# The memory layer's query products inside the lookup's block

## The diff under test

The stage `memory_queries` is gone. Its products and evictions stand in the lookup's block: first the eight heads of the first half of the tokens, then tile 0's first two pairs of heads are scored, then the products of the second half follow with pairs 2 and 3 in between. They use the two banks `out` of the lookup instead of four of their own. The ring is one tensor; `w` lies in slots 8 to 11 and `XLT` in slots 12 to 15, so that GpSimd waits for all products ahead of head 1 of tile 0. The keys load in the norm. The scatters of the old stage are sent at the head of the lookup's block, 38 instead of 42, and four more in the tables' stage.

```diff
--- before.py
+++ after.py
...
@@ -42,7 +42,7 @@
 RING = 8
 GROUP = EP // NT
 GROUPS = 4
-BY_DST = {"norm0": (0, 8), "queries": (8, 50), "norm1": (50, 58), "tables": (58, EP)}
+BY_DST = {"norm0": (0, 8), "queries": (8, 46), "norm1": (46, 54), "tables": (54, EP)}
 QUAD = 4
 GROUPED = EP // QUAD
 FOLDS = 4
...
@@ -1383,41 +1383,7 @@
 LOWS = 4
 
 
-def memory_queries(nc, c, w, bias, q, ahead, scatter):
...
-def memory_lookup(nc, c, a, q, keys):
+def memory_lookup(nc, c, a, q, keys, w, bias, rows, scatter):
 
 
 
...
@@ -1439,7 +1405,6 @@
         memory = [s.sb(f"memory{u}", [P, HEADS * TOPK], I32) for u in range(2)]
         share = [s.sb(f"share{u}", [P, HEADS, TOPK]) for u in range(2)]
         norms = s.sb("norms", [P, HEADS])
-        rows = [s.sb(f"rows{k}", [P, 2 * D]) for k in range(ROWS)]
         inner = [s.sb(f"inner{k}", [P, PART]) for k in range(ROWS // PART)]
         value = [s.sb(f"value{k}", [P, PART]) for k in range(ROWS // PART)]
         diag = [s.sb(f"diag{k}", [P, P]) for k in range(ROWS)]
...
@@ -1455,6 +1420,7 @@
         dotted, valued, spread, used, added = (s.sem(n) for n in ("dotted", "valued", "spread", "used", "added"))
         counted, kept = s.sem("counted"), s.sem("kept")
         marked = s.sem("marked")
+        projected, biased = s.sem("projected"), s.sem("biased")
         landed = c.landings.take([NT * HEADS * TOPK // ROWS] * ROWS)
         STEPS = 15
         PAIRS = HEADS // 2
...
@@ -1504,9 +1470,25 @@
                         if more and h == PAIRS + 1:
                             raise_scores(T + 1)
 
-                for p in range(PAIRS):
-                    place_queries(0, p)
+                def keep_queries(h, n):
+                    act.wait_ge(projected, n * HEADS + h + 1)
+                    act.activation(q[:, h, n * D:(n + 1) * D], out[h % 2][:], ACT.Identity, bias=bias[:, h:h + 1])\
+                        .then_inc(biased, 1)
+
+                for h in range(HEADS):
+                    keep_queries(h, 0)
+                act.wait_ge(biased, HEADS)
+                for h in range(HEADS):
+                    if h < 2:
+                        place_queries(0, h)
+                    else:
+                        keep_queries(h - 2, 1)
+                        if h < PAIRS:
+                            place_queries(0, h)
                 raise_scores(0)
+                for h in (HEADS - 2, HEADS - 1):
+                    keep_queries(h, 1)
+                act.wait_ge(biased, 2 * HEADS)
                 over_tiles(tile)
 
             @block.tensor
...
@@ -1544,20 +1526,42 @@
                         for e in counts_at(T, h):
                             count(e)
 
-                for p in range(PAIRS):
-                    score_pair(0, p)
+                def project(h, n):
+                    i = n * HEADS + h
+                    if i >= 2:
+                        pe.wait_ge(biased, i - 1)
+                    for k in range(DC):
+                        last = pe.matmul(out[h % 2][:], w[:, k, h * P:(h + 1) * P], c.XLT[:, k, n * D:(n + 1) * D],
+                                         start=k == 0, stop=k == DC - 1)
+                    last.then_inc(projected, 1)
+
+                for h in range(HEADS):
+                    project(h, 0)
+                for h in range(HEADS):
+                    if h < 2:
+                        score_pair(0, h)
+                    else:
+                        project(h - 2, 1)
+                        if h < PAIRS:
+                            score_pair(0, h)
+                for h in (HEADS - 2, HEADS - 1):
+                    project(h, 1)
+                pe.wait_ge(biased, 2 * HEADS)
                 over_tiles(tile)
 
             @block.gpsimd
             def _(pool):
+                scatter[0].send(pool, *scatter[1])
                 for T in range(NT):
                     pool.wait_ge(indexed, T + 1)
                     for h in range(HEADS):
+                        if T == 0 and h == 1:
+                            pool.wait_ge(projected, 2 * HEADS)
                         for k in range(TOPK):
                             slot = h % 2 * TOPK + k
                             pool.wait_ge(used, (T * HEADS + h) * TOPK + k + 1)
                             pool.indirect_dma_start(
-                                rows[slot][:], None, a["L0_ffn_w_rows"],
+                                rows[:, slot, :], None, a["L0_ffn_w_rows"],
                                 bass.IndirectOffsetOnAxis(ap=memory[T % 2][:, h * TOPK + k:h * TOPK + k + 1], axis=0))\
                                 .then_inc(landed[slot][0], 16)
 
...
@@ -1995,17 +1999,15 @@
 
     with Stage(nc, "m0g") as s:
         q = s.sb("q", [P, HEADS, N])
-        keys_ahead = Weights(s)
-        keys = keys_ahead.add("keys", [P, HEADS, NKEYS], a["L0_ffn_keys_t"])
-        with Stage(nc, "m0h") as t:
-            c.XLT = t.sb("xlt", [P, DC, N])
-            ahead = Weights(t)
-            w = ahead.add("w", [P, DC, HEADS * P], by_rows(a["L0_ffn_Wq"]))
-            bias = ahead.add("bias", [P, HEADS], a["L0_ffn_bq_t"])
-            scatter = Scatter(c, 1, c.loose_d, c.by_dst)
-            norm(nc, c, "m0n", c.X, c.XL, turned=c.XLT, scatter=(scatter, BY_DST["norm0"]), ahead=ahead)
-            memory_queries(nc, c, w, bias, q, keys_ahead, (scatter, BY_DST["queries"]))
-        memory_lookup(nc, c, a, q, keys)
+        ahead = Weights(s)
+        rows = s.sb("rows", [P, ROWS, 2 * D])
+        w, c.XLT = rows[:, ROWS - 2 * DC:ROWS - DC, :], rows[:, ROWS - DC:ROWS, :]
+        ahead.load(w, by_rows(a["L0_ffn_Wq"]))
+        bias = ahead.add("bias", [P, HEADS], a["L0_ffn_bq_t"])
+        keys = ahead.add("keys", [P, HEADS, NKEYS], a["L0_ffn_keys_t"])
+        scatter = Scatter(c, 1, c.loose_d, c.by_dst)
+        norm(nc, c, "m0n", c.X, c.XL, turned=c.XLT, scatter=(scatter, BY_DST["norm0"]), ahead=ahead)
+        memory_lookup(nc, c, a, q, keys, w, bias, rows, (scatter, BY_DST["queries"]))
 
 
 def layer1_messages(nc, c, a):
...
```

More of the change, by code:

```diff
@@ L1530, in sum_up @@
                         slot = h % 2 * TOPK + k
-                        pe.matmul(out[u][:], diag[slot][:], rows[slot][:, D:2 * D],
+                        pe.matmul(out[u][:], diag[slot][:], rows[:, slot, D:2 * D],
                                   start=h == 0 and k == 0, stop=h == HEADS - 1 and k == TOPK - 1).then_inc(used, 1)
@@ L1652, in weigh @@
                                         landed[first + k][1] + (T * (HEADS // 2) + h // 2 + 1) * 16)
-                            last = dve.scalar_tensor_tensor(out=rows[first + k][:, 0:D], in0=c.XL[:, T, :], scalar=1.0,
-                                                            in1=rows[first + k][:, 0:D], op0=ALU.mult, op1=ALU.mult,
+                            last = dve.scalar_tensor_tensor(out=rows[:, first + k, 0:D], in0=c.XL[:, T, :], scalar=1.0,
+                                                            in1=rows[:, first + k, 0:D], op0=ALU.mult, op1=ALU.mult,
                                                             accum_out=inner[place][:, k:k + 1])
```

## What the kernel has to compute

```python
q = (x @ Wq + bq).reshape(-1, N_HEADS, D_KEYS)            # 8 heads of 128
q1, q2 = (q[..., :HALF], q[..., HALF:])
s1 = jnp.einsum('bhc,hnc->bhn', q1, keys[:, 0])           # 256 keys a half
s2 = jnp.einsum('bhc,hnc->bhn', q2, keys[:, 1])
s1t, i1 = lax.top_k(s1, TOP_K)                            # 8 of 256
s2t, i2 = lax.top_k(s2, TOP_K)
all_scores = (s1t[..., :, None] + s2t[..., None, :]).reshape(-1, N_HEADS, TOP_K * TOP_K)
all_idx = (i1[..., :, None] * N_KEYS + i2[..., None, :]).reshape(-1, N_HEADS, TOP_K * TOP_K)
scores, best = lax.top_k(all_scores, TOP_K)
indices = jnp.take_along_axis(all_idx, best, axis=-1)
w_d = w_down[indices]                                     # 64 rows of 512 a token
w_u = w_up[indices]
inner = jnp.einsum('bd,bhkd->bhk', x, w_d)
vals = jax.nn.relu(inner) * jax.nn.softmax(scores, axis=-1)
out = jnp.einsum('bhk,bhkd->bd', vals, w_u)
```

## Baseline

| what | value |
|---|---|
| median time, 3 runs | 2669.69 us (2669.68 to 2669.74) |
| the profiled execution: time, span | 2665.76 us, 2664.0 us |
| TensorE busy | 2085.1 us (78%) |
| VectorE busy | 1739.4 us (65%) |
| GpSimd busy | 1561.3 us (59%) |
| gathers of the lookup (L1559) | 512, 993 ns each; 6.1 us from issue to landing |
| from one gather's issue to the next, late in the lookup | 1.24 us |
| last gather issued | 1188.89 us |
| ranking of tile 0's pairs 0 and 1 | starts at 504.14 and 507.22 us |
| scatters (L642) | 136, 970 ns each (median); the last starts at 1323.4 us |
| products of the next layer's tables | until 1336.6 us |
| last transpose eviction of the norm ahead | until 443.66 us |

### Profiler output for the unedited kernel

How to read it: one execution, slowest core, us unless ns; L and a number is a source line. 1 busy time by engine, 2 the same in 40 slices (tenths; PEclk the granted TensorE clock), 3 DMA queues, 4 the chain that set the end, 5 groups by cost and what they waited for, 6 DMA issues and landing times. The chain is left out here.

```text
span 2664.0 us, 23922 instructions
## 1 busy us (share of the span) xinstructions
PE 2085.1 (78%) x5190; PEld 893.5 (34%) x5190; DVE 1739.4 (65%) x4493; ACT 656.2 (25%) x1801; POOL 1561.3 (59%) x1563
## 2 busy tenths in 40 slices
PE   6986887678878788777989849485788777588975
PEld 3442223234334344333433224243222224133232
DVE  7765774388888878762156850625999992456853
ACT  3530001122222222220000011004777774010000
POOL 5775776477777777765667720003888870047720
PEclk9998999889989998998999979778999998799987
DMA  5556664099999999994267710004666640057711
GB/s 192 210 209 165 209 211 128 25 403 407 405 406 399 406 392 410 399 385 140 80 199 210 203 44 0 8 17 160 222 219 219 205 161 17 0 176 209 209 40 51
DMA packets 184319, 542.87 MB, mean 204 GB/s; under 512 B 47132, under 2 KB 49648, under 8 KB 179392
## 3 DMA queue, kind: packets, MB, share of 16 engines
q0 software_dynamic: 136080, 459.45, 48.2%
q1 hardware_dynamic: 48128, 82.20, 9.5%
HBM read 485.86 MB, written 55.69 MB: 203 GB/s over the span
## 5 line engine op out<-in xcount | busy, mean ns | idle before, releaser
L1559 POOL DMA_INDIRECT m_rows<-in_L_ffn_w_rows,m_memory x512 | 508.4, 993 | 183.2 <-issue 111.3
L1531 PE MATMUL m_out<-m_rows,m_diag 128*128 128x512 f32 x1024 | 495.9, 637 | 131.1 <-ACT m_diag L1497 131.0
L1653 DVE SCALAR_TENSOR_TENSOR m_rows<-XL,m_rows 128x512 f32<-128x512 f32 x512 | 335.1, 689 | 91.9 <-DMA m_rows<-in_L_ffn_w_rows,m_memory 90.3
L1531 PEld LDWEIGHTS m_out<-m_rows,m_diag 128*128 128x128 f32 x1024 | 199.8, 202 | 387.4 <-issue 223.5
L1497 ACT ACTIVATE m_diag<-ident,m_value 128x128 f32<-128x128 f32 x512 | 163.6, 390 | 500.7 <-DVE m_value L1659 500.7
L1852 PE MATMUL t_part<-t_mess,t_hot 128*128 128x512 f32 x288 | 159.5, 635 | 85.6 <-DVE t_mess L1897 68.5
L925 PE MATMUL l0a_part<-l0a_rows,l0a_hot 128*128 128x512 f32 x288 | 155.3, 636 | 47.8 <-DMA l0a_rows<-rows,l0a_at 42.0
L1791 POOL DMA_INDIRECT t_rows<-rows,t_at x144 | 164.8, 1145 | 29.9 <-issue 20.7
L1878 DVE TENSOR_TENSOR tg_total<-tg_total,t_part 128x1024 f32 x144 | 174.2, 1210 | 10.1 <-issue 7.0
L642 POOL DMA_INDIRECT by_dst<-loose_d,slot x136 | 133.0, 978 | 76.8 <-issue 40.2
L339 POOL DMA_INDIRECT by_src<-pre_ring,slot x136 | 134.6, 990 | 59.1 <-issue 39.9
(11 more groups left out here) (394 smaller groups left out, 3062.9 us busy)
## 6 DMA issues: line engine op xcount, KB each, us to landing
t_fil<-by_src SPq DMA_DIRECT2D x36, 1040.0 KB, 5.7
m_rows<-in_L_ffn_w_rows,m_memory POOLq DMA_INDIRECT x512, 6.1
rows<-l1t_row SPq DMA_DIRECT2D x32, 256.0 KB, 2.0
l1w_w<-in_L_gnn_W_rel SPq DMA_DIRECT2D x4, 1024.0 KB
l1h_w<-in_L_gnn_W_ffn SPq DMA_DIRECT2D x2, 2048.0 KB, 7.4
l0a_rows<-rows,l0a_at POOLq DMA_INDIRECT x144, 3.6
l1a_rows<-rows,l1a_at POOLq DMA_INDIRECT x144, 3.7
t_rows<-rows,t_at POOLq DMA_INDIRECT x144, 3.9
```

The costliest lines, as they stand in the source:

```text
L1531: pe.matmul(out[u][:], diag[slot][:], rows[slot][:, D:2 * D], start=h == 0 and k == 0, stop=h == HEADS - 1 and k == TOPK - 1).then_inc(use ...
L1559: pool.indirect_dma_start(rows[slot][:], None, a["L0_ffn_w_rows"], bass.IndirectOffsetOnAxis(ap=memory[T % 2][:, h * TOPK + k:h * TOPK + k ...
L1653: last = dve.scalar_tensor_tensor(out=rows[first + k][:, 0:D], in0=c.XL[:, T, :], scalar=1.0, in1=rows[first + k][:, 0:D], op0=ALU.mult, o ...
```

## Measured

New time over old: 0.992, so faster.

The changed kernel takes 2647.7 us (median of 4 runs, 2646.18 to 2649.74) against 2669.72 us of the kernel before in the same comparison (4 runs); the ratio is 0.992, 95% interval 0.9908 to 0.9932. It is 22.0 us faster; the forecast was 2644 us.

The account below looks back on a forecast made before the run. The prediction took the kernel as serial up to tile 0's ranking, then bound by gathers with full DMA engines. 2669.7 - 29.5 (earlier ranking) + 3.6 (pairs 2 and 3 behind products) = 2643.8 us; forecast 2644, range 2639 to 2650.

Parts of the forecast that it names:

- Main cause: Ahead of tile 0: eight products instead of sixteen and one end of stage fewer; ranking starts 29.5 us sooner.
- The start of the gathers: Lookup: ranking starts near 474.6 instead of 504.14, gathers near 499.5 us, 26 us sooner.
- The 3.6 us that were added: Tile 0's ranking: pairs 2 and 3 each stand behind a product with its eviction, copies and scores; 5.9 us a step.
- The new waits: Ahead of head 1: remaining products end near 508, head 0's gathers keep GpSimd busy until 509.5; the wait costs nothing.
- The scatters: GpSimd, head of the lookup's block: its 38 scatters end near 494 us.
- The four scatters moved to the tables' stage: GpSimd's later stage: they lengthen it to about 1329.5 us, before the table products' 1336.6.
- The early load of the keys: Norm: the keys' 1 MB should land before it ends; 0 to 2 us.
- the stream of gathers keeps its pace: Lookup, with DMA engines full: the layer ends earlier by what its first gather gains.
- a stall of the ring: Lookup's gathers: the exception to the layer ending earlier by the first gather's gain; no size given.
- The sum: Whole kernel: 2669.7 - 29.5 + 3.6 = 2643.8 us.
- The way it could have come out slower: Merged block: clock falls to 1.2 GHz, products double, head 1's gathers start 28 us late, 2698 us; chance of slower 0.02.

## Afterwards

### Why the prediction was right, and where a step was wrong

**Main cause, as forecast: tile 0's ranking no longer stands behind all sixteen query products.** The gathers of the memory rows set the pace of this layer, so the layer ends earlier by what the first gather gains. With eight products ahead instead of sixteen the first gather started at 499.46 us instead of 525.47. With only this split undone, and everything else of the change kept, the kernel took 2673.26 us, against 2647.7 for the change and 2669.6 for the kernel before. The split is worth about 25 us; all the rest of the change together costs 3.7 (the ring's new place, below, costs that much by itself).

**The start of the gathers: right.** The forecast put ranking at 474.6 and the first gather at 499.5 us; they came at 474.59 and 499.46. The 3.6 us that were added because the scores of tile 0's third and fourth pairs of heads stand behind products showed as waits of 0.57 and 2.77 us, 3.3 together.

**The new waits: right.** GpSimd must not touch the slots that hold the weights before the last product. That product ended at 508.06 us, before the gather it could have held up (510.31). The scatters ended at 493.44 us, before the first gather. The four scatters moved to the tables' stage ended at 1310.4 us, before the table products' 1317.4. The early load of the keys cost little: the norm, from its first statistics to its last eviction, took 13.88 and 14.29 us in the changed kernel's two traces (13.65 to 14.22 in the other four with this load) and 13.62 before (13.83 with the ring moved), inside the 0 to 2 us that were allowed.

**The step that failed: that the stream of gathers keeps its pace.** The prediction named a stall of the ring as the exception and put no time on it. The sum took over all 26 us from the first gather to the end, 2643.8 us; the measured 2647.7 and, in a second series of four runs, 2649.62 are 3.9 and 5.8 above it. Making the ring one tensor, allocated ahead of the norm, also moved it, from a multiple of 256 bytes in each partition to 224 bytes past one. Of the gathers' 4 KB packets 98% had taken 159 ns or less; now 40% did, and the mean went from 163.9 to 165.2 ns, 0.8% more. As the DMA engines are full (share 1.02 from 560 to 1160 us), the gathers took 670.7 and 669.3 us from first to last instead of 663.4, in part as waits for a free slot (5.7 us where there had been 0.3). The kernel before with nothing but its ring moved to 224 past a multiple took 2673.35 us, ratio 1.0015 (1.0004 to 1.0026), 3.7 us more. The changed kernel with 32 or 288 bytes of padding, which bring the ring back to a multiple, took 2645.24 and 2644.64 us, within 1.5 us of the sum. With 96 bytes, which leave it 64 bytes past one, it took 2649.47.

The Trainium skill (DMA: Bandwidth & Descriptors, How a descriptor splits into AXI transactions) says that a transfer whose range doesn't begin at a multiple of 256 bytes starts with a whole piece from the multiple below it, of which only the tail is used. The traces agree that such a place costs time. The page tells this of what a transfer reads; here it is the place written that lies off the multiple. By its rule a 4096-byte transfer would take, as an estimate, 135 beats (of 32 bytes) 224 bytes past a multiple and 130 at 64 past, against 128 on it, which is 5.5% and 1.6% more; counted in pieces it would be 17 against 16 at both places. Measured were means of 165.2 to 165.5 ns 224 bytes past and 164.8 ns 64 past, against 163.6 to 164.0 on a multiple, about 1% and 0.6% more. That is less than either count gives, and the two places are much closer than the beats would have them. Here the measurement decides.

**The way it could have come out slower: only a trace of it.** The danger named was that the granted clock falls to 1.2 GHz in the merged block and doubles the time of the products. In the changed kernel's two traces TensorE was at 1.00 (2.4 GHz) from the first product on. In two others with the merged block (32 bytes of padding; split undone) the first four instructions or so ran at 1.2 GHz (granted clock 0.50 from 446 to 449 us), which cost 1.7 us. This is a few instructions and not the block; whether the merged block makes it likelier, the traces don't settle, as four traces with full clock from the first product on (twice the change, 288 and 96 bytes of padding) stand beside two without. The kernel before, with its ring in place and with it moved, showed it in neither of its two traces.

**What stays open.** With the ring on a multiple, the changed kernel's gathers still took 666.9 and 666.0 us, against 663.4 in the one trace of the kernel before. That trace's execution, at 2665.76 us, was itself 4 us under the median of its kernel, so this may be the spread of single executions; no second trace of it was taken. GpSimd's own issuing varied from trace to trace by about as much: 508.4 us in all in that trace, 510.5 and 510.9 in the two on a multiple, and 504.5 to 510.4 with the ring off one, so it does not go with the ring's place.

### What to carry to other kernels

When a stream of transfers sets the pace, look at what stands ahead of its first one, and put only the work there that the first tile needs. The rest can run beside the first tile's ranking and the first transfers: here eight of the sixteen products did, for 3.3 us of waits against 29.5 us won ahead of the ranking. Then check that the stream itself is untouched: joining, padding or reordering buffers moves the targets of transfers, and where the DMA engines are full, a start off a multiple of 256 bytes cost 3.7 us in the kernel before and, between medians (2648.95 and 2644.64 us), 4.3 in the changed one. Compare the bytes moved in a fixed window of the stream before and after; that shows it at once, while the busy share (1.02 in both) hides it.

### What was not expected of the hardware

- The place where a gather lands in SBUF changes the length of its packets: 98% of those of 4 KB took 159 ns or less on a multiple of 256 bytes (three traces), and 35% to 40% at 64 and at 224 past one (five traces).
- GpSimd's issue of a gather took 0.94 us in most of the lookup and 0.97 or 0.98 in 41 of the last 64 gathers of the changed kernel's first trace (1.28 us from one to the next instead of 1.24), 1.3 us more in all. This went with the ring's place: in the last tile 20 to 41 gathers took so long in the traces with it off a multiple, and 1 to 3 in those with it on one. Why is not shown. Rows of the timeline of the changed kernel, early and at the end of the lookup:

```profile
547.68 0.95 POOL L1563 DMA_INDIRECT m0g_rows<-in_L_ffn_w_rows,m_memory  x1 [0.30 <-PE m_out L1513]
...
1166.27 0.98 POOL L1563 DMA_INDIRECT m0g_rows<-in_L_ffn_w_rows,m_memory  x1 [0.30 <-issue]
1167.55 0.98 POOL L1563 DMA_INDIRECT m0g_rows<-in_L_ffn_w_rows,m_memory  x1 [0.30 <-issue]
1168.83 0.98 POOL L1563 DMA_INDIRECT m0g_rows<-in_L_ffn_w_rows,m_memory  x1 [0.30 <-issue]
1170.12 0.97 POOL L1563 DMA_INDIRECT m0g_rows<-in_L_ffn_w_rows,m_memory  x1 [0.30 <-PE m_out L1513]
```

- The clock at the start of the first layer's hidden products was 0.72 in one execution of the changed kernel and 1.00 in another. The first eviction came 4.16 us after ScalarE was free instead of 2.46, and with what preceded it in the same stage this took 2.5 us of the gain in the first trace (18.45 us ahead of the kernel before when the stage began, 15.99 at that eviction).
